# Causal linear attention rebuilt in chunks of 64 in fp32, with work moved from VectorE to GpSimd

### What is the reference?

```python
# linear attention: 16 heads of 8, q and k rotated, phi(x) = elu(x) + 1
def step(carry, qkv):
    K_sum, KV = carry
    q_t, k_t, v_t = qkv
    K_sum = K_sum + k_t
    KV = KV + k_t[..., :, None] * v_t[..., None, :]
    num = jnp.einsum('bhd,bhde->bhe', q_t, KV)
    den = jnp.maximum(jnp.einsum('bhd,bhd->bh', q_t, K_sum), EPS)
    return ((K_sum, KV), num / den[..., None])
Y @ Wo.T

# each of the two layers: 8 heads of 64, windows of 64 looking one back
q, k, v = jnp.split(shift_token(x) @ wqkv, 3, axis=-1)
q = l2norm(q) * qs
k = l2norm(k) * ksc
q, k = rotary_xpos(q, k)
x = x + local_attention(q, k, v) @ wo
h = layernorm(shift_token(x)) * lg + lb
a, g = jnp.split(h @ w1 + b1, 2, axis=-1)
x = x + (a * gelu(g)) @ w2 + b2
```

### What was edited?

The linear attention is computed in chunks of 64 tokens: scores are 64 x 64 per head and chunk, in fp32, against a copy of the queries that is zero outside its head's slot (one VectorE operation), so masking takes two operations of 128x512 per tile. The values carry a column of ones per head (16 x 9 columns), so that numerators and denominators come from the same products; the division is three VectorE operations, after which the rows are transposed on TensorE and copied by ScalarE. Phi, the lowering of the weights and the set-up of tables and masks move from VectorE to GpSimd. The queries of the window attention are multiplied by their inverse norm on GpSimd, and the scale of the exponential and the product on the maxima go. b2 becomes a row of the w2 weights against a constant row of the hidden activations. Weights come in laid out (transposed Wq, Wk, Wv, Wo; fewer and larger loads). The variance's epsilon is added on GpSimd. The step lists of all engines are in a new order. The diff, cut to its core:

```diff
+    put("causal", (p[:, None] % CHUNK <= np.arange(CHUNK)[None, :]))
+    put("slot", p[:, None] // LA_DH % SLOTS == np.arange(SLOTS)[None, :])
+    put("head", p[:, None] // LA_DH == np.arange(LA_HEADS)[None, :])
...
+                def turned_linear(st, banks):
 
                     to, j = take(banks, 0), st.j
-                    pe.wait_ge(*dve_aphi.at(st))
-                    if st.name() == ("at", 0, 0, 0):
-                        pe.wait_ge(const_loaded, 16)
-                    pe.matmul(to[:, 0:P], cst("causal"), la_phi[:, st.n, j, D:2 * D], start=True, stop=(j == 0),
-                              skip_group_check=True)
+                    pe.wait_ge(*pool_aphi.at(st))
+                    pe.transpose(to[:, 0:P], la_phi[:, st.n, j, 0:D], ident)
+                    pe.transpose(to[:, P:2 * P], la_phi[:, st.n, j, D:2 * D], ident).then_inc(pe_at.of(st), 1)
+
+                def state_linear(st, banks):
+
+                    to, j = take(banks, 0), st.j
+                    pe.wait_ge(*pool_aphi.at(st))
+                    pe.wait_ge(*act_av.at(st))
                     for past in range(j):
-                        pe.matmul(to[:, 0:P], cst("ones"), la_phi[:, st.n, past, D:2 * D], start=False,
-                                  stop=(past == j - 1), skip_group_check=True)
+                        pe.matmul(to[:, VCOLS:2 * VCOLS], la_phi[:, st.n, past, D:2 * D], la_v[:, st.n, past, :],
+                                  start=(past == 0), stop=(past == j - 1), skip_group_check=True)
+                    pe.matmul(to[:, 2 * VCOLS:3 * VCOLS], la_phi[0:CHUNK, st.n, j, D:2 * D], la_v[0:CHUNK, st.n, j, :],
+                              start=True, stop=True, skip_group_check=True).then_inc(pe_st.of(st), 1)
...
+                def scores_linear(st, banks):
+
+                    a = st.j % 2
+                    pe.wait_ge(*act_aq.at(st))
+                    pe.wait_ge(*dve_qslot.at(st))
+                    for g in range(2):
+                        to = take(banks, g)
+                        rows = slice(32 * g, 32 * g + 32)
+                        for c in range(2):
+                            at_ = slice(c * CHUNK, (c + 1) * CHUNK)
+                            mm = pe.matmul(to[at_, 0:256], la_cols[rows, a, P + c * CHUNK:P + (c + 1) * CHUNK],
+                                           la_qslot[rows, a, :, at_], start=True, stop=True)
+                    mm.then_inc(pe_as.of(st), 1)
...
+                        pe.matmul(to[:, 0:VCOLS], la_cols[:, a, 0:P], la_state[:, a, 0, :], start=True, stop=False,
                                   skip_group_check=True)
-                    pe.wait_ge(*pool_slots.at(st))
-                    for sl in range(SLOTS):
-                        pe.wait_ge(*dve_sm.at(st, sl + 1))
-                        for g in range(GROUPS):
-                            mm = pe.matmul(to[32 * g:32 * g + 32, 0:P], la_vslot[:, a, g * SLOTS + sl, :],
-                                           la_sm[:, a, sl, g, :], start=(j == 0 and sl == 0), stop=(sl == SLOTS - 1),
-                                           skip_group_check=True)
+                    pe.matmul(to[CHUNK:P, 0:VCOLS], la_cols[:, a, CHUNK:P], la_state[:, a, 1, :], start=(j == 0),
+                              stop=False, skip_group_check=True)
+                    for half in range(2):
+                        pe.wait_ge(*dve_sm.at(st, half + 1))
+                        for n in range(LA_HEADS // 2):
+                            head = SLOTS * (n // SLOTS * 2 + half) + n % SLOTS
+                            mine = slice(head * (LA_DH + 1), (head + 1) * (LA_DH + 1))
+                            for c in range(2):
+                                rows = slice(c * CHUNK, (c + 1) * CHUNK)
+                                mm = pe.matmul(to[rows, mine], la_sm[rows, a, half, n, :], la_v[rows, st.n, j, mine],
+                                               start=(j == 0 and c == 0), stop=True, skip_group_check=True)
...
-                    pe.matmul(to[:, 0:SPAN_TILES * D], cst("ones")[0:1, :],
-                        b2_row[:, st.l, :].unsqueeze(1).to_broadcast(
-                        [1, SPAN_TILES, D]), start=True, stop=False, skip_group_check=True)
...
+                            k = n + 1 if c == 2 else n
+                            mm = pe.matmul(to[:, at_ * D:(at_ + 1) * D], hidden[0:k, c, j * P:(j + 1) * P],
+                                           w2_sb[0:k, st.l, c, :], start=(c == 0), stop=(c == 2))
...
-                def phi_linear(st, b):
-
-                    a = st.j % 2
-                    dve.wait_ge(*act_aexp.at(st))
-                    dve.scalar_tensor_tensor(out=la_phi[:, st.n, st.j, :], in0=la_tb[:, a, :], scalar=PHI_SCALE,
-                                             in1=la_phi[:, st.n, st.j, :], op0=ALU.min,
-                                             op1=ALU.add).then_inc(dve_aphi.of(st), 1)
...
-                def parts_linear(st, b):
...
-                    dve.wait_ge(*pe_stack.at(st, back=2))
-                    dve.tensor_tensor(la_q_parts[:, a, :, 1, :, :], heads8(phi[:, 0:D]).unsqueeze(2).to_broadcast(
-                        [P, LA_HEADS, 2, LA_DH]), la_q_parts[:, a, :, 0, :, :],
-                        ALU.subtract).then_inc(dve_parts.of(st), 1)
-                    dve.tensor_tensor(la_k_parts[:, a, :, :, 1, :], heads8(phi[:, D:2 * D]).unsqueeze(2).to_broadcast(
-                        [P, LA_HEADS, 2, LA_DH]), la_k_parts[:, a, :, :, 0, :],
...
+                def slots_linear(st, b):
+
+                    dve.wait_ge(*act_aq.at(st))
                     dve.wait_ge(*pe_as.at(st, back=2))
-                    dve.tensor_copy(la_stacks[:, st.j % 2, 1, :, :],
-                        bank[b[0]].bitcast(f16)[:, GROUPS * P:].rearrange(
-                        "p (g t) -> p g t", g=GROUPS)).then_inc(dve_stack.of(st), 1)
-
-                def out_linear(st, b):
-
-                    dve.wait_ge(*pe_ao.at(st))
-                    dve.wait_ge(*act_rt.at(st))
-                    dve.tensor_tensor(y_cols[:, st.n, st.j * P:(st.j + 1) * P], bank[b[0]][:, 0:P], la_rt[:, :],
-                                      ALU.mult).then_inc(dve_ao.of(st), 1)
-
-                def divide_linear(st, b):
-
-
-                    j, a, of = st.j, st.j % 2, bank[b[0]]
-                    q_rows = la_phi[:, st.n, j, 0:D]
-                    dve.wait_ge(*pe_ak.at(st))
-                    dve.wait_ge(*pe_rt.at(st, back=2))
-                    dve.tensor_tensor(la_tmp[:, a, :], of[:, 0:P], q_rows, ALU.mult).then_inc(dve_aden.of(st), 1)
+                    dve.tensor_tensor(la_qslot[:, st.j % 2, :, :],
+                                      bank[b[0]][:, 0:P].unsqueeze(1).to_broadcast([P, SLOTS, P]),
+                                      cst("slot").unsqueeze(2).to_broadcast([P, SLOTS, P]),
+                                      ALU.mult).then_inc(dve_qslot.of(st), 1)
...
-                    dve.tensor_reduce(la_den[:, :, 0], heads8(la_tmp[:, a, :]), AX.X,
-                        ALU.add).then_inc(dve_aden.of(st), 1)
-                    dve.wait_ge(*dve_aden.at(st, 3))
-                    dve.tensor_reduce(la_rden[:, a, :], la_den[:, :, :], AX.X, ALU.max).then_inc(dve_aden.of(st), 1)
-                    dve.wait_ge(*dve_aden.at(st, 4))
-                    dve.reciprocal(la_rden[:, a, :], la_rden[:, a, :]).then_inc(dve_aden.of(st), 1)
-                    dve.wait_ge(*dve_aden.at(st, 5))
-                    dve.tensor_copy(heads8(la_rexp[:, a, :]), la_rden[:, a, :].unsqueeze(2).to_broadcast(
-                        [P, LA_HEADS, LA_DH])).then_inc(dve_aden.of(st), 1)
...
+                    dve.tensor_tensor(la_state[:, st.j % 2, first:, :].rearrange("p c (h e) -> p c h e", e=LA_DH + 1),
+                                      states(bank[b[0]][:, (1 + first) * VCOLS:3 * VCOLS]),
+                                      cst("head").unsqueeze(1).unsqueeze(3).to_broadcast(
+                                          [P, 2 - first, LA_HEADS, LA_DH + 1]),
+                                      ALU.mult).then_inc(dve_state.of(st), 1)
...
-                    for sl in range(SLOTS):
-                        dve.wait_ge(*pe_as.at(st, sl + 1))
-                        dve.tensor_tensor(la_sm[:, a, sl, :, :],
-                                          bank[b[sl]][:, :].rearrange("p (g q) -> p g q", g=GROUPS),
-                                          cst("causal").unsqueeze(1).to_broadcast([P, GROUPS, P]),
+                    for half in range(2):
+                        dve.wait_ge(*pe_as.at(st, half + 2))
+                        dve.tensor_tensor(la_sm[:, a, half, :, :],
+                                          bank[b[half]][:, :].rearrange("p (h q) -> p h q", q=CHUNK),
+                                          cst("causal").unsqueeze(1).to_broadcast([P, LA_HEADS // 2, CHUNK]),
                                           ALU.mult).then_inc(dve_sm.of(st), 1)
...
```

(78 more changed lines are left out.)

577 lines of the change are left out of this document (236 added, 341 removed).

### What did one profiled run look like?

One profiled execution on the slowest core, in us unless ns is written; L12 is line 12 of the kernel. 1 busy time (PEld: TensorE's weight loads), 2 busy tenths in 40 slices (PEclk: granted clock), 3 DMA queues, 4 the chain that ended last, 5 costly groups with the idle time before them and its releaser, 6 DMA issues.

```text
span 295.3 us, 7301 instructions; the slowest of 8 cores (288.4 to 295.3 us)
## 1 busy us (share of the span) xinstructions
PE 227.5 (77%) x2488; PEld 161.1 (55%) x2488; DVE 211.9 (72%) x617; ACT 199.2 (67%) x558; POOL 137.8 (47%) x222
## 2 busy tenths in 40 slices
PE   1677727469798799897697888688989778887891
PEld 1354614237466576555485476565767636665571
DVE  3689999998989975998554897524965557455363
ACT  1253452364995689577998777999868876994330
POOL 5320211186348622488924696823864127624112
PEclk9959996977999999999997999999999899996597
DMA  5958000020002000020003003000010011000001
GB/s 127 280 118 221 1 4 0 2 49 4 3 21 53 2 2 0 21 57 0 2 2 72 19 22 73 0 2 3 18 38 2 1 34 40 0 2 20 0 0 54
DMA packets 10563, 10.14 MB, mean 34 GB/s; under 512 B 3316, under 2 KB 7711, under 8 KB 10399
## 3 DMA queue, kind: packets, MB, share of 16 engines
q1 hardware_dynamic: 10527, 9.68, 13.0%
HBM read 5.48 MB, written 0.52 MB: 20 GB/s over the span
## 4 chain that ended last, share of the span: by engine, by line
PE 38%; DVE 24%; ACT 21%; issue 11%; POOL 3%; DMA 1%; SPq 1%; POOLq 0%; ACTq 0%; DVEq 0%
ACT probs L966 10%; PE bank L715 5%; PE bank L783 4%; DVE la_sm L1187 4%; PE bank L772 4%; PE bank L743 3%; PE bank L727 3%; PE bank L834 3%; PE bank L819 2%; PE bank L755 2%; ACT probs_t L855 2%; DVE qk_sum L1211 2%; PE bank L607 2%; PE bank L737 2%; DVE qk_rows L1226 2%
## 5 line engine op out<-in xcount | busy, mean ns | idle before, releaser
L966 ACT ACTIVATE probs<-bank,s_low,qk_rnorm 128x128 f32<-128x128 f32 x128 | 56.8, 476 | 3.2 <-DVE s_low L1247 2.9
L1456 POOL TENSOR_TENSOR probs<-probs,s_rden 128x512 f32<-128x512 f32 x32 | 32.9, 1050 | 51.4 <-DVE s_rden L1255 51.4
L715 PE MATMUL bank<-wqkv_sb,h_cols 128*128 128x512 f16 x144 | 35.9, 386 | 7.8 <-DVE la_tb L1114 2.8
L1442 POOL TENSOR_TENSOR qk_rows<-qk_rows,qk_tmp 128x512 f32<-128x512 f32 x32 | 40.7, 1271 | 0.4 <-DVE qk_tmp L1229 0.4
L966 ACT ACTIVATION_READ_ACCUMULATOR probs<-bank,s_low,qk_rnorm 128x1 f32 x128 | 28.5, 222 | 0.0
L1241 DVE TENSOR_REDUCE s_low<-bank 128x4 f32<-128x512 f32 x32 | 20.6, 684 | 10.7 <-PE bank L743 10.5
L715 PEld LDWEIGHTS bank<-wqkv_sb,h_cols 128*128 128x128 f16 x144 | 12.9, 99 | 26.2 <-DVE la_tb L1114 3.8
L924 ACT ACTIVATE qk_sq<-bank 128x512 f32<-128x512 f32 x32 | 18.3, 603 | 10.0 <-PE bank L715 9.8
L1226 DVE TENSOR_TENSOR qk_rows<-bank,rope 128x512 f32<-128x512 f32 x32 | 21.9, 683 | 2.0 <-POOL qk_rows L1442 1.7
L819 PE MATMUL bank<-h_cols,w_sb 128*128 128x256 f16 (+1 forms) x144 | 21.0, 291 | 2.9 <-ACT probs L966 1.5
L1211 DVE TENSOR_REDUCE qk_sum<-qk_sq 128x16 f32<-128x1024 f32 x16 | 19.4, 1213 | 4.4 <-ACT qk_sq L924 4.4
(11 more groups left out here) (162 smaller groups left out, 556.8 us busy)
## 6 DMA issues: line engine op xcount, KB each, us to landing
v_even<-v_rows SPq DMA_DIRECT2D x28, 128.0 KB, 2.3
qk_rows<-in_constants SPq DMA_DIRECT2D x1, 1024.0 KB
hidden<-in_L_ffn_wqkv SPq DMA_DIRECT2D x1, 768.0 KB
k_cols<-in_L_ffn_wqkv SPq DMA_DIRECT2D x1, 768.0 KB
x_in<-in_L_attn_x SPq DMA_DIRECT2D x2, 256.0 KB, 5.0
wo_sb<-in_L_ffn_wo SPq DMA_DIRECT2D x2, 256.0 KB
out<-x_in SPq DMA_DIRECT2D x4, 128.0 KB, 1.9
probs<-in_L_ffn_w SPq DMA_DIRECT2D x1, 341.0 KB
```

What stands on the lines that cost most here:

```text
L715: mm = pe.matmul(to[:, :], h_cols[st.l][:, x_half, st.j * P:(st.j + 1) * P], wqkv_sb[:, st.l, w_half, w * INNER:(w + 1) * INNER], start=(n ...
L966: act.activation(probs[st.l][:, n, :], bank[b[half]][:, c * P:(c + 1) * P], ACT.Exp, bias=s_low[st.l][:, a, n:n + 1], scale=qk_rnorm[st.l] ...
L1442: pool.tensor_tensor(rows(w), rows(w), qk_tmp[l][:, w, :], ALU.add).then_inc(pool_qk.of(st), 1)
L1456: pool.tensor_tensor(probs[l][:, mine, :], probs[l][:, mine, :], s_rden[l][:, a, mine].unsqueeze(2).to_broadcast([P, PAIRS, P]), ALU.mult) ...
```

### What were the times without the change?

| what | before |
|---|---|
| median of 3 runs | 294.67 us (294.01 to 297.59) |
| span of the profiled core | 295.3 us |
| TensorE busy | 227.5 us (77%) |
| VectorE busy | 211.9 us (72%) |
| ScalarE busy | 199.2 us (67%) |
| GpSimd busy | 137.8 us (47%) |
| chain of work that ended last, by engine | PE 38%, DVE 24%, ACT 21%, issue 11%, POOL 3% |
| VectorE busy in the stretch from 20 to 140 us | 109.2 of 120 us |

### What did the forecast say?

The prediction took VectorE to bound the stretch where most of the change acts: about 34 us net off it, 10 taken back for other limits, 1 or 2 us gained in the second half, giving 269 us, range 255 to 284.

### Faster or slower?

Slower: a run takes 2.7% more time than it did.

The changed kernel is slower, not faster. It takes 303.09 us (median of 4 runs, 301.99 to 304.05) against 294.57 us for the kernel before in the same runs: a ratio of 1.027, 95% interval 1.019 to 1.035. The profiled execution took 302.61 us, and its slowest core, core 4, had a span of 300.8 us.

A forecast was written before the change was run, and what follows sets the result against it.

The forecast's parts named there:

- VectorE sets the pace from 20 to 140 us: Where most of the change acts, VectorE is the limit: busy 19.72 of 20 us from 40 to 60 us, 18.26 from 80 to 100.
- About 34 us leave VectorE: On VectorE, some 49 us of masking, splits, phi, copies, old output work and set-up go, 15 us come: net about 34.
- TensorE's gains and losses are about even: TensorE loses the stacking transposes and bias products but gains small products; the net was put at about even.
- Ten of the 34 us go to the next limit, 24 are kept: Of VectorE's 34 us, 10 are taken back because other engines and the chain between them become the limit first.
- GpSimd gets some 45 us, mostly hidden: GpSimd gets query products, phi and set-up, near 45 us; most fits idle time, but 1 us joins each tile's chain.
- the other side: Slower, chance 0.04: the first layer waits for GpSimd's exposed set-up and 16 serial products of 1.04 us, giving 303 us.
- The second half stays nearly as it is: The second half of the kernel barely changes, 1 or 2 us better by the bias and the maxima.

### Why was the prediction wrong?

The prediction said 269 us, with a range of 255 to 284 us and a chance of 0.88 of being faster; measured were 303.09 us, against 294.57 us before the change.

The main cause: in the linear attention the change gave TensorE more work, many small fp32 products above all, and TensorE had no room for it. Up to the ninth of the 16 groups of q, k, v products, ahead of which all of the linear attention stands, the kernel lost 15 us (the group starts at 174.8 and not 159.7 us); behind it a gain in ScalarE's exponentials took back about half.

**VectorE sets the pace from 20 to 140 us: right up to about 66 us, too far behind it.** VectorE was busy for 109.2 of the 120 us. But in the chain of waits of the kernel before it held 35 of the 46 us from 20 to 66 us, and only 18 of the 74 us from 66 to 140 us, where TensorE held 27 and ScalarE 23. A busy engine is not yet the one that is waited for.

**About 34 us leave VectorE: right in kind, a little large.** Its busy time fell by 28.0 us, from 211.9 to 183.9 us. Some 4 of the missing 6 us are in six normalisations, which grew from 2.0 to 6.2 us beside GpSimd's work (the last section shows one pair). VectorE is no longer the limit in this stretch.

**TensorE's gains and losses are about even: this is the step that failed, and it is the main cause of the slowdown.** The prediction put this term at nothing, in one sentence and without counting products. Each of 8 tiles got 32 products of 64x64 weights by nine columns in place of 16 products of 128 columns, and the group went from 8.8 to 24.0 us. The scores went from one fp16 pass to fp32, from 3.7 to 14.4 us. TensorE's busy time rose by 21.6 us, and in the stretch from 40 to 60 us, which VectorE had filled, it is now busy for 19.82 of 20 us. With the 32 products made into 8 of 36 columns, the same 288 columns (three of four heads then get the scores of the first), the kernel took 295.05 us against 296.4 us before on the same chip, 9.4 us less than with the change whole (by the ratios, 0.995 against 1.027). With the weights back on VectorE and the scores in one fp16 pass, without their low parts, as well it came to 288.99 us against 296.13 us. And with unused products added to TensorE in the same stage, 36.7 us more of its busy time made the kernel 28 us longer. What counted was the number of products and hardly their columns: a record of nine columns came every 55 ns at the lower clock, and one of 36 columns every 62 ns. That they wait for their weights is not shown by a run of its own. The Trainium skill, "TensorE: Matmul & The Clock Gate", section "LDWEIGHTS (loading the stationary operand)", puts a weight load at its columns divided by 1.2, in ns. For 64 columns an estimate by it is 53 ns; the 55 ns agree, at the lower clock only, as at full clock the records came every 31 ns.

**TensorE's clock: not in the prediction, and the second half of the same step.** Before the change TensorE ran this stage mostly at the upper of its two levels: core 6 has a granted clock of 0.97 and 1.00 from 20 to 40 us. After it the clock is 0.50 there. The 32 small products of a tile take 3.52 us at 1.2 GHz and 1.97 us at 2.4 GHz, and five of the eight tiles of core 4 ran at the lower level. An estimate from these rows: all at the upper level they would take 16 us in place of 24.0, still 7 more than the 8.8 us before. So in this group about half of the growth is the products and half is the clock.

**Ten of the 34 us go to the next limit, 24 are kept: nothing was kept.** VectorE's relief is worth only what the next engine leaves. TensorE had 9.5 us of slack in the 20 us from 40 to 60 us, and the change used up nearly all of it.

**GpSimd gets some 45 us, mostly hidden: too small, and hidden as far as it was tried.** It got 59.7 us more, and its share of the chain of waits rose from 3% to 16%. Putting weights and tables back on VectorE took 22.9 us from it and changed nothing (ratio 1.026); without the query product the ninth group of q, k, v products started at 175.0 and not 174.8 us. Only once TensorE's small products were fewer did the weights give 2.6 us. So the other side was named with the right time, 303 us, but by the wrong way: it was to be GpSimd's products and weights in series.

**The second half stays nearly as it is: missed.** The exponential without the norm as its scale takes 389 instead of 476 ns, 11.8 us of ScalarE's time, and with the queries' normalisation put back the kernel took 316.19 us, 10.7 us more than the changed kernel. The prediction counted this part as a cost on GpSimd, but it is the part of the change that gains. The kernel after is 15 us behind at the ninth group of q, k, v products and 8 us behind at the end, so this half came out 7 us shorter.

Two things stay open. One is the share of the clock in the time: no run held the upper level in the linear attention, so what it would give back was not measured, nor was what in the new mix of products keeps the clock down. With 8 larger products in place of 32 it was low at first as well: these lasted 300 ns in the first tiles and 223 ns in a later one. The other is the new order of the step lists, which no run put back.

### What carries over to other kernels?

Before work leaves a full engine, sum for each other engine what it gains in the same stretch, in products and not only in columns; the slack there bounds the gain. Look also at which of its two clock levels TensorE had in the rows that are used. Read from the chain of waits, and not from the busy share, how far the full engine sets the pace. Many tiny products cost by their number: one of 36 columns cost almost what one of 9 does. (Here it was a measurement and no remedy, as the heads in one product share their scores.) An operand that moves from an instruction of ScalarE into the data can be worth more than the pass that it costs on an idle engine.

### What did the runs show of the hardware that was not expected?

- TensorE stayed at a granted clock of 0.50 from 20 to 36 us in every window looked at on core 3 while it was busy 2.00 of 2.00 us, after 16 dense products had been issued at the start and a nearly idle stretch had followed. Six dense fp16 products of 368 or 512 columns in each tile did not lift it: 0.50 from 20 to 80 us on core 1. On core 6 of the changed kernel it rose at about 46 us, after a run of products with 128 and 64 rows, and was back at 0.50 by 50 us, after a tile of small products.
- Two normalisations of 128x128 on VectorE took 2.05 us, where two took 0.76 us in the kernel before. They began at 84.76 us beside GpSimd's division of the probabilities, which ran from 84.70 for 2.04 us. The mean of this group up to 145 us rose from 382 ns before to 1073 ns after, and was 480 ns with the weights and tables back on VectorE. With 8 products in place of 32, two of them took 3.03 us on the chain that sets the time. The Trainium skill, "SBUF — State Buffer", section "SBUF: two separate sides", says that GpSimd and VectorE, when VectorE runs in a mode that uses two ports, share a pair of ports under an exclusive lock, held for the whole instruction. The two equal spans agree with it; that the normalisation runs in such a mode is not seen in a row.

The timeline of VectorE and then of GpSimd, core 4 of the kernel after, shows the pair:

```profile
84.76 2.05 DVE L992 TENSOR_SCALAR x_res<-x_in,ln_mv_mid,ln_rstd_mid 128x128 f32<-128x128 f32 x2
```

GpSimd in the same stretch:

```profile
84.70 2.04 POOL L1351 TENSOR_TENSOR probs<-probs,s_rden 128x512 f32<-128x512 f32 x2
```
